# Residuals of the second layer's keys as negated identity products in PSUM, state sums on VectorE and GpSimd

## Chip, core and metric

The kernel runs on one core of a Trainium2 chip. A time is the device time of one launch in microseconds (us); lower is better. The core has TensorE (PE in the profile, PEld its weight loads), VectorE (DVE), ScalarE (ACT), GpSimd (POOL) and SyncE (SP, here the queue that issues DMAs).

## What is computed

Two layers over x (2 x 256 x 256), with a context of 2 x 4096 x 256. Each layer has cross-attention to the context, a recurrent or state-space part and a feed-forward part. The change lies in the state-space part of layer 0, under which the kernel also computes keys and values of layer 1's attention, as they depend on the context alone:

```python
xr = x @ W_in; x_inner, res = jnp.split(xr, 2, axis=-1)
xc = silu(causal_conv4(x_inner) + conv_b)
delta, Bm, Cm = softplus(p[..., 0]), p[..., 1:17], p[..., 17:]   # p = xc @ W_x
h[t] = exp(delta[t] * A) * h[t-1] + delta[t] * Bm[t] * xc[t]     # 16 states n, 512 channels
y[t] = sum_n Cm[t, n] * h[t, :, n]
y = (y + xc * D_param) * silu(res); x = x + y @ W_out

K = ctx @ Wk.T + bk; V = ctx @ Wv.T + bv                         # layer 1, 16 heads of 16
```

## The kernel before

Keys are kept as three bf16 parts whose sum is the f32 key: first part k1 = bf16(k), second k2 = bf16(k - k1), third k3 = bf16(k - k1 - k2). They go to DRAM (`k_parts`) and are loaded again by the attention.

The loop of the state-space stage has 16 slots, n = 2i + s, one for each state. It also has 16 chunks of 512 context rows, and slot n takes chunk n. Every engine has its own in-order queue, written out by hand in `ssm_pe`, `ssm_act`, `ssm_pool` and `ssm_dve`; semaphores order them against each other. `ssm_slots` runs the slots: 14 in a hardware loop of two slots a turn, the last two written out.

In slot n, TensorE spreads row n+1 of B over 128 partitions into PSUM bank 7 (`spread_b`, L1016), projects the chunk to keys of half 0 (L313, f32, bank 4) and to half its values (L322, bank 6), spreads row n of C into bank 7 (`spread_c`, L1024), projects keys of half 1 (bank 5) and the other values, and adds outputs 0 and 1 to the sums in banks 0 and 1 by products with the f32 identity (`y_sum`, L1030). An f32 product of 512 columns shows as two matmuls. Ahead of the loop the same banks are started with xc * D_param (L1009).

ScalarE copies the spread of B (`copy_b`, L1080), computes the decays exp(delta * A) of 512 rows for the four channel groups m (`decays`, L1086, banks 2 and 3), writes first parts of the keys (`kv_act_hi`, L342), copies values (`kv_act_values`, L355, two of 256 columns a half) and writes second parts from the residual (`kv_act_mid`, L360).

VectorE runs four scans over time (L1180), writes the residual k - k1 of each half to SBUF as f32 (`kv_dve`, L385), multiplies the states with C (outputs, L1188, `hc`) and adds output 2 to its sum in SBUF (L1195). GpSimd makes the scans' inputs u * B (L1121), third parts (`kv_pool`, L397) and adds output 3 (L1128). A bank of keys is free for the next chunk once its residual is made (`kv_res`).

SyncE loads the chunk after next when a slot's values are projected (`kv_load_ahead`), and stores six key parts of each chunk, three a half once the third part of that half is made, and one store of values (`kv_store`, L300 and L304). Two store buffers alternate; `kv_act_hi` waits until the stores of the chunk two slots back have landed (`kv_kstored`). After the last stores have landed SyncE loads the weights of the mixing stage (L1701, L1702), and `mix_pe` waits for them ahead of its keep-busy products (L452).

Of the kernel before, what the change touches and what calls it, by code (L numbers as in the profile page):

```python
# [23 lines left out]
NG = H // HG  # L24
# [76 lines left out]
def build(nc, A, out):  # L101
    ctx = ExitStack()
    with ctx:
# [23 lines left out]
        identb = sb("identb", [128, 128], BF16)  # L127
        zsel = sb("zsel", [128, HG], F32)
# [116 lines left out]
        xcd = hc  # L245
# [61 lines left out]
        def kv_pe(e, L, i, s, between=None):  # L307
            c = 2 * i + s + NCH * L
            e.wait_ge(*ctx_sem(L, i, s))
            for half in range(2):  # L310
                e.wait_ge(sem(f"kv_res{half}"), c + 1)
# [33 lines left out]
        def kv_act_values(e, L, i, s, half):  # L345
# [4 lines left out]
            for st in range(2):  # L350
                to, of = kv_value_tile(s, half, st)
                if L == 0:
                    e.activation(kv_own_values(c, half, st), of[:, 0], ACT.Identity)
                    to, of = to[:, 1:NG], of[:, 1:NG]
                e.activation(to, of, ACT.Identity).then_inc(sem("kv_vcopied"), 1)  # L355

        def kv_act_mid(e, L, i, s, half):
            c = 2 * i + s + NCH * L
            e.wait_ge(sem(f"kv_res{half}"), c + 2)
            e.activation(kb(s, half, 1), kres(half), ACT.Identity).then_inc(sem(f"kv_mid{half}"), 1)  # L360

        def kv_act(e, i, s):
# [7 lines left out]
            kv_act_mid(e, 0, i, s, 0)  # L370
            kv_act_values(e, 0, i, s, 1)
            kv_act_mid(e, 0, i, s, 1)

        def kv_dve(e, L, i, s, between=None):
            c = 2 * i + s + NCH * L
            for half in range(2):
# [4 lines left out]
                if L == 0:  # L381
                    e.tensor_tensor(kres(half), PS[:, 4 + half, :], kb(s, half, 0), ALU.subtract)\  # L382
                        .then_inc(sem(f"kv_res{half}"), 1)
                else:
                    e.scalar_tensor_tensor(out=kres(half), in0=PS[:, 4 + half, :], scalar=col(CBK + half),  # L385
                                           in1=kb(s, half, 0), op0=ALU.add, op1=ALU.subtract)\
                        .then_inc(sem(f"kv_res{half}"), 1)
# [5 lines left out]
        def kv_pool(e, L, i, s):  # L393
            c = 2 * i + s + NCH * L
# [579 lines left out]
        def ssm_slots(e, slot):  # L974

            with e.Fori(0, NS // 2 - 1) as i:
# [5 lines left out]
        def ssm_pe(e):  # L982
# [22 lines left out]
            e.wait_ge(sem("c_dve"), 2)  # L1005

            for m_ in range(2):
                e.wait_ge(sem("ssm_xcd"), m_ + 1)
                e.matmul(PS[:, m_, :], identf[:, :], xcd[:, m_, :], start=True, stop=False,  # L1009
                         skip_group_check=True).then_inc(sem(f"ssm_hfree{m_}"), 1)  # L1010
# [16 lines left out]
            def y_sum(n):  # L1027
                for m_ in range(2):
                    e.wait_ge(sem("ssm_hc"), 4 * n + m_ + 9)
                    e.matmul(PS[:, m_, :], identf[:, :], hc[:, m_, :], start=False, stop=True,  # L1030
                             skip_group_check=True).then_inc(sem(f"ssm_hfree{m_}"), 1)

            def slot(i, s, more=True):
# [3 lines left out]
                kv_pe(e, 1, i, s, lambda place: spread_c(n, more) if place == 1 else None)  # L1037
                y_sum(n)
# [11 lines left out]
        def ssm_act(e):  # L1050
# [22 lines left out]
            e.wait_ge(sem("c_dve"), 2)  # L1073
# [15 lines left out]
            def slot(i, s, more=True):  # L1089
# [4 lines left out]
                kv_act_hi(e, 1, i, s, 0)  # L1094
                kv_act_values(e, 1, i, s, 0)
                kv_act_hi(e, 1, i, s, 1)
                if more:
                    decays(n + 1, (0, 1))
                kv_act_mid(e, 1, i, s, 0)
                kv_act_values(e, 1, i, s, 1)  # L1100
                kv_act_mid(e, 1, i, s, 1)
# [5 lines left out]
        def ssm_pool(e):  # L1107
# [15 lines left out]
            def slot(i, s, more=True):  # L1123
                if more:
                    inputs(2 * i + s + 1, 1 - s)
                kv_pool(e, 1, i, s)
                e.wait_ge(sem("ssm_hc"), 4 * (2 * i + s) + 12)
                e.tensor_tensor(ysum[3], ysum[3], hc[:, 3, :], ALU.add).then_inc(sem("ssm_hfree3"), 1)  # L1128
# [3 lines left out]
            for name, n in (("ssm_xcd", 2), ("ssm_hfree2", 1), ("ssm_hfree3", 1)):  # L1132
# [872 lines left out]
```

## Time and profile before

| | |
|---|---|
| median of 3 runs | 1303.69 us (1302.53 to 1304.68) |
| the profiled execution | 1303.74 us |
| its span in the trace | 1301.9 us |
| mean granted clock of TensorE | 0.958 of full speed |
| busy: TensorE, VectorE, ScalarE, GpSimd | 93%, 78%, 66%, 50% of the span |
| state-space loop | about 577 to 727 us of the span |

Times in the trace are us from the span's start. Busy shares are means over stages of different kinds, so the stretch of the loop is read by itself. A busy TensorE is not TensorE at its peak. Neighbouring instructions of one engine overlap a little, so the distance between starts is shorter than one's duration.

### The profile page before, as it was taken

To read this page: it belongs to the slowest core of one execution; us is meant where nothing else is said; L and a number is where in the kernel's file an instruction comes from. 1 tells how busy PE (TensorE), PEld (TensorE's weight loads), DVE (VectorE), ACT (ScalarE), POOL (GpSimd) and SP (SyncE) were. 2 spreads that over 40 slices of the span, in tenths; PEclk is the share of its full clock that TensorE was granted. 3 is DMA by queue.
4 is the path that set the end of the run, shared out by engine and by line. 5 is a ranking of instruction groups with operands and counts; after the bars stand their busy time and mean duration, and the time that the engine had idled before them with its cause. 6 is when DMAs were issued, how large, how long until landed. Compare 5 with 4: busy or idle time off the path is not lost.

```text
span 1301.9 us, 25403 instructions
## 1 busy us (share of the span) xinstructions
PE 1217.1 (93%) x8911; PEld 633.8 (49%) x8911; DVE 1018.6 (78%) x2252; ACT 864.2 (66%) x1154; POOL 646.8 (50%) x364
## 2 busy tenths in 40 slices
PE   7989899999999999979999869999999999998886
PEld 3656444444444456526666541344444444445443
DVE  3337799999999992269999759888888888893676
ACT  2434467667767767547777365589898898897623
POOL 2236603323381040019999328377777777775600
PEclk9989899999999999989999985799999999998998
DMA  6888696576555501105666779044354454400000
GB/s 208 268 259 239 189 204 156 136 187 154 134 139 124 100 6 68 42 0 166 206 211 199 186 204 188 12 89 97 71 98 89 78 100 82 85 2 25 1 1 17
DMA packets 98927, 156.82 MB, mean 120 GB/s; under 512 B 9553, under 2 KB 56401, under 8 KB 98305
## 3 DMA queue, kind: packets, MB, share of 16 engines
q1 hardware_dynamic: 95600, 147.65, 45.7%
q10 hardware_dynamic: 3216, 7.71, 2.0%
q8 instruction: 68, 1.11, 0.4%
q14 instruction: 43, 0.34, 0.1%
HBM read 112.37 MB, written 42.95 MB: 119 GB/s over the span
## 4 chain that ended last, share of the span: by engine, by line
PE 79%; DVE 6%; ACT 6%; issue 5%; DMA 2%; POOL 1%; SPq 1%; ACTq 0%; POOLq 0%; DVEq 0%
PE PS L623 17%; PE PS L573 17%; PE PS L604 16%; PE PS L313 9%; PE PS L322 8%; ACT Pz L745 3%; PE PS L1030 2%; ACT Pz L743 1%; PE PS L452 1%; PE PS L597 1%; PE PS L894 1%; DMA v_ones<-Pz 1%; DVE Pz L666 1%; PE PS L887 1%; DVE Kz L1149 1%
## 5 line engine op out<-in xcount | busy, mean ns | idle before, releaser
L745 ACT ACTIVATE Pz<-PS 128x1024 f32<-128x1024 f32 x488 | 475.4, 1020 | 148.8 <-PE PS L604 146.0
L573 PE MATMUL PS<-Kz,Qz 96*128 96x512 bf16 x1024 | 364.6, 399 | 21.1 <-DMA Qz<-q_parts 9.5
L666 DVE CUSTOM_DVE_ANT_0 Pz<-PS,Tz 128x512 bf16<-128x512 f32 x512 | 329.3, 689 | 50.2 <-PE PS L573 49.3
L763 POOL TENSOR_TENSOR Pz<-Pz 128x1024 int32<-128x1024 int32 x128 | 302.4, 2363 | 122.3 <-ACT Pz L745 122.0
L604 PE MATMUL PS<-Qz,Kz 99*128 99x256 bf16 x2048 | 312.8, 275 | 15.6 <-ACT PS L749 9.9
L663 DVE TENSOR_REDUCE mx<-PS 128x1 f32<-128x512 f32 x448 | 289.8, 687 | 22.5 <-PE PS L573 21.8
L623 PE MATMUL PS<-Pz,Vz 128*17 128x256 f32 x4096 | 274.1, 386 | 2.4 <-POOL Pz L763 2.2
L604 PEld LDWEIGHTS PS<-Qz,Kz 99*128 99x128 bf16 x2048 | 189.9, 98 | 140.2 <-issue 46.0
L573 PEld LDWEIGHTS PS<-Kz,Qz 96*128 96x128 bf16 x1024 | 99.2, 98 | 176.8 <-DVE mx L666 74.3
L623 PEld LDWEIGHTS PS<-Pz,Vz 128*17 128x17 f32 x4096 | 94.6, 97 | 137.7 <-issue 70.9
L1215 POOL TENSOR_SCALAR Tz<-Pz 128x1024 bf16<-128x1024 int32 x16 | 58.1, 3630 | 150.7 <-DMA Pz<-in_mask_pieces 150.7
L397 POOL TENSOR_TENSOR Pz<-Pz 128x512 bf16<-128x512 f32 x64 | 74.0, 1165 | 96.3 <-ACT Pz L360 96.3
L749 ACT ACTIVATE PS<-Tz 128x1024 f32<-128x1024 bf16 x96 | 98.7, 1028 | 3.0
L313 PE MATMUL PS<-Tz 128*128 128x512 f32 x128 | 64.7, 630 | 7.4 <-DMA Tz<-in_wv 7.4
L322 PE MATMUL PS<-Tz 128*128 128x256 f32 x256 | 62.7, 389 | 3.7 <-ACT Pz L355 3.7
L313 PE MATMUL PS<-Pz,Kz 128*128 128x512 f32 x128 | 61.9, 606 | 0.0
L382 DVE TENSOR_TENSOR Pz<-PS,Pz 128x512 f32<-128x512 f32 x32 | 22.0, 687 | 49.4 <-ACT Pz L342 49.4
L322 PE MATMUL PS<-Kz,Pz 128*128 128x256 f32 x256 | 60.5, 379 | 0.0
L322 PEld LDWEIGHTS PS<-Tz 128*128 128x128 f32 x256 | 50.1, 196 | 20.4 <-ACT Pz L355 6.9
L322 PEld LDWEIGHTS PS<-Kz,Pz 128*128 128x128 f32 x256 | 48.8, 191 | 20.9 <-issue 15.9
L1121 POOL TENSOR_TENSOR Vz<-Kz,Qz 128x512 f32<-128x512 f32 x32 | 39.7, 1268 | 34.2 <-ACT Qz L1080 34.2
L660 DVE CUSTOM_DVE_ANT_0 Pz<-PS,Tz 128x512 bf16<-128x512 f32 x64 | 43.9, 686 | 12.4 <-PE PS L573 11.9
(232 smaller groups left out, 1304.2 us busy)
## 6 DMA issues: line engine op xcount, KB each, us to landing
k_parts<-Pz SPq DMA_DIRECT2D x192, 128.0 KB
Kz<-k_parts SPq DMA_DIRECT2D x64, 384.0 KB, 4.7
Kz<-k_parts SPq DMA_DIRECT2D x64, 256.0 KB, 5.5
Vz<-v_ones SPq DMA_DIRECT2D x56, 272.0 KB, 6.0
v_ones<-Pz SPq DMA_DIRECT2D x16, 544.0 KB, 3.8
Kz<-k_parts SPq DMA_DIRECT2D x64, 128.0 KB, 5.9
Pz<-in_mask_pieces SPq DMA_DIRECT2D x16, 512.0 KB, 6.9
Pz<-in_ctxT SPq DMA_DIRECT2D x16, 512.0 KB, 3.6
```

What stands on the lines that cost most here:

```text
L313: m = e.matmul(PS[:, 4 + half, :], wk[L][:, k, half * 128:half * 128 + 128], ctxb(L, i, s)[:, k, :], start=(k == 0), stop=(k == KC - 1))
L322: m = e.matmul(PS[:, 6, st * D:st * D + D], ctxb(L, i, s)[:, k, t * 128:t * 128 + 128], wv[L][:, k, :], start=(k == 0), stop=(k == KC - 1))
L397: e.tensor_tensor(kb(s, half, 2), kres(half), kb(s, half, 1), ALU.subtract)\
L573: e.matmul(PS[:, unit_bank(L, k, u) if bank is None else bank, :], Qz[0:ROWS, o:o + 128], Kz[b][0:ROWS, hh, c * CH:c * CH + CH], start=Tru ...
L604: m = e.matmul(PS[:, bank, o:o + T], Kz[b][0:KROWS, hh, i * 128:i * 128 + 128], Qz[0:KROWS, q:q + T], start=(L == 0 or i % 2 == 0), stop=T ...
L623: m = e.matmul(PS[32 * hh:32 * hh + VW, 6, 0:T], Vz[:, b, o:o + VW], probs(i)[:, hh * T:hh * T + T], start=(i == 0), stop=(i == NT - 1), s ...
L663: e.tensor_reduce(to, ps, AX.X, ALU.max).then_inc(sem("at_seen"), 1)
L666: e.tensor_tensor_reduce(junk[:, u % 3, :], ps, masks[:, tt, c * CH:c * CH + CH], 1.0, LOWEST, ALU.add, ALU.max, to).then_inc(sem("at_seen ...
L745: m = e.activation(probs(i), PS[:, 2 * (i % 2):2 * (i % 2) + 2, :].rearrange("p a n -> p (a n)"), ACT.Exp)
L749: e.activation(PS[:, 2:4, :].rearrange("p a (h t) -> p (a h) t", h=2), maskTs[:, i + 2:i + 3, :].broadcast_to([128, HG, T]), ACT.Identity)\
L763: e.tensor_tensor(to, to, shown[:, i // 2:i // 2 + 1, :].broadcast_to([128, HG, T]), ALU.mult)\
L1215: e.tensor_scalar(maskall[:, p * 1024:p * 1024 + 1024], maski[p % 2], 0.0, MASKED, ALU.is_equal, ALU.mult).then_inc(sem("mask_done"), 1)
```

## The change

In the loop, the residuals of layer 1's keys are no longer computed by VectorE and GpSimd. `lessb`, minus the identity in bf16, is made once. After ScalarE has written a part, TensorE adds its product with `lessb` to the bank of the keys (`kv_pe_less`), so that the bank holds the residual without bias, and ScalarE reads the next part from the bank (`kv_act_rest`, second and third). A bank is free for the next chunk when the third part is read (`kv_lo`). The second and third part of half 1 are finished in the next slot. The two value copies of a half become one of 512 columns.

The identity products of the state sums go, ahead of the loop too. VectorE starts all four sums with xc * D_param and adds outputs 0 and 1, in banks 0 and 1; GpSimd adds outputs 2 and 3 in SBUF. The first two slots are written out ahead of the hardware loop, which now has 12. The other hunks drop the argument L from `kv_dve`, `kv_pool` and `kv_act_mid`, now used by layer 0 alone.

```diff
@@ -125,6 +125,7 @@
         wo_pad = sb("wo_pad", [128, NG, D], F32)
         identf = sb("identf", [128, 128], F32)
         identb = sb("identb", [128, 128], BF16)
+        lessb = sb("lessb", [128, 128], BF16)
         zsel = sb("zsel", [128, HG], F32)
         onesf = sb("onesf", [128, 128], F32)
         bcself = sb("bcself", [96, 32], F32)
...
@@ -308,7 +308,7 @@
             c = 2 * i + s + NCH * L
             e.wait_ge(*ctx_sem(L, i, s))
             for half in range(2):
-                e.wait_ge(sem(f"kv_res{half}"), c + 1)
+                e.wait_ge(sem(f"kv_lo{half}" if L else f"kv_res{half}"), c + 1)
                 for k in range(KC):
                     m = e.matmul(PS[:, 4 + half, :], wk[L][:, k, half * 128:half * 128 + 128], ctxb(L, i, s)[:, k, :],
                                  start=(k == 0), stop=(k == KC - 1))
@@ -347,17 +347,33 @@
             if half == 0:
                 e.wait_ge(sem(f"kv_vstored{s}"), 16 * (i + NCH // 2 * L + 1))
             e.wait_ge(sem("kv_vps"), 2 * c + 1 + half)
-            for st in range(2):
+            if L:
+                to = vb(s).rearrange("p g (t h w) -> p g t h w", t=4, w=VW)[:, :, 2 * half:2 * half + 2, :, 0:DH]
+                of = PS[:, 6, :].rearrange("p (t g h d) -> p g t h d", t=2, g=NG, d=DH)
+                e.activation(to, of, ACT.Identity).then_inc(sem("kv_vcopied"), 2)
+            for st in range(0 if L else 2):
                 to, of = kv_value_tile(s, half, st)
                 if L == 0:
                     e.activation(kv_own_values(c, half, st), of[:, 0], ACT.Identity)
                     to, of = to[:, 1:NG], of[:, 1:NG]
                 e.activation(to, of, ACT.Identity).then_inc(sem("kv_vcopied"), 1)
 
-        def kv_act_mid(e, L, i, s, half):
-            c = 2 * i + s + NCH * L
+        def kv_act_mid(e, i, s, half):
+            c = 2 * i + s
             e.wait_ge(sem(f"kv_res{half}"), c + 2)
             e.activation(kb(s, half, 1), kres(half), ACT.Identity).then_inc(sem(f"kv_mid{half}"), 1)
+
+        def kv_pe_less(e, i, s, half, part):
+
+            e.wait_ge(sem(f"kv_{('hi', 'mid')[part]}{half}"), 2 * i + s + NCH + 1)
+            e.matmul(PS[:, 4 + half, :], lessb[:, :], kb(s, half, part), start=False, stop=(part == 1),
+                     skip_group_check=True).then_inc(sem(f"kv_res{half}"), 1)
+
+        def kv_act_rest(e, i, s, half, part):
+
...
                 e.wait_ge(sem(f"kv_lo{half}"), c + 1)
-                if L == 0:
-                    e.tensor_tensor(kres(half), PS[:, 4 + half, :], kb(s, half, 0), ALU.subtract)\
-                        .then_inc(sem(f"kv_res{half}"), 1)
-                else:
-                    e.scalar_tensor_tensor(out=kres(half), in0=PS[:, 4 + half, :], scalar=col(CBK + half),
-                                           in1=kb(s, half, 0), op0=ALU.add, op1=ALU.subtract)\
-                        .then_inc(sem(f"kv_res{half}"), 1)
+                e.tensor_tensor(kres(half), PS[:, 4 + half, :], kb(s, half, 0), ALU.subtract)\
+                    .then_inc(sem(f"kv_res{half}"), 1)
                 if between:
                     between(1 + half)
             if between:
                 between(3)
 
-        def kv_pool(e, L, i, s):
-            c = 2 * i + s + NCH * L
+        def kv_pool(e, i, s):
+            c = 2 * i + s
             for half in range(2):
                 e.wait_ge(sem(f"kv_mid{half}"), c + 1)
...
@@ -973,7 +984,9 @@
 
         def ssm_slots(e, slot):
 
-            with e.Fori(0, NS // 2 - 1) as i:
+            slot(0, 0, first=True)
+            slot(0, 1)
+            with e.Fori(1, NS // 2 - 1) as i:
                 slot(i, 0)
                 slot(i, 1)
...
@@ -1002,12 +1015,7 @@
             m.then_inc(sem("ssm_bcps"), 1)
             e.wait_ge(sem("ssm_dt"), 1)
             e.wait_ge(sem("ssm_bcp"), 3)
-            e.wait_ge(sem("c_dve"), 2)
-
-            for m_ in range(2):
-                e.wait_ge(sem("ssm_xcd"), m_ + 1)
-                e.matmul(PS[:, m_, :], identf[:, :], xcd[:, m_, :], start=True, stop=False,
-                         skip_group_check=True).then_inc(sem(f"ssm_hfree{m_}"), 1)
+            e.wait_ge(sem("c_dve"), 3)
 
             def spread_b(n):
 
...
-            def y_sum(n):
-                for m_ in range(2):
-                    e.wait_ge(sem("ssm_hc"), 4 * n + m_ + 9)
-                    e.matmul(PS[:, m_, :], identf[:, :], hc[:, m_, :], start=False, stop=True,
-                             skip_group_check=True).then_inc(sem(f"ssm_hfree{m_}"), 1)
-
-            def slot(i, s, more=True):
+            def slot(i, s, first=False, more=True):
                 n = 2 * i + s
                 if more:
                     spread_b(n + 1)
-                kv_pe(e, 1, i, s, lambda place: spread_c(n, more) if place == 1 else None)
-                y_sum(n)
+
+
+                def between(place):
+                    if place == 0 and not first:
+                        kv_pe_less(e, *((i, 0) if s else (i - 1, 1)), 1, 1)
+                    if place == 1:
+                        spread_c(n, more)
+                        kv_pe_less(e, i, s, 0, 0)
+                    if place == 2:
+                        kv_pe_less(e, i, s, 0, 1)
+                    if place == 3:
+                        kv_pe_less(e, i, s, 1, 0)
+
+                kv_pe(e, 1, i, s, between)
+                if not more:
+                    kv_pe_less(e, i, s, 1, 1)
 
             spread_b(0)
...
@@ -1070,7 +1086,7 @@
             e.activation(tmp, tmp2, ACT.Ln, bias=1.0).then_inc(sem("ssm_ln"), 1)
             table_of(e, ACT.Exp)
             e.wait_ge(sem("ssm_dt"), 1)
-            e.wait_ge(sem("c_dve"), 2)
+            e.wait_ge(sem("c_dve"), 3)
 
             e.wait_ge(sem("ssm_azero"), 1)
 
@@ -1086,19 +1102,24 @@
                     e.activation(v3(abar[m_])[:, :, 1:T], v3(dt)[:, :, 1:T], ACT.Exp,
                                  scale=acoef[:, bass.ds(n * DC + m_, 1)]).then_inc(sem("ssm_abar"), 1)
 
-            def slot(i, s, more=True):
+            def slot(i, s, first=False, more=True):
                 n = 2 * i + s
                 if more:
                     copy_b(n + 1, 1 - s)
                 decays(n, (2, 3))
                 kv_act_hi(e, 1, i, s, 0)
+                if not first:
+                    kv_act_rest(e, *((i, 0) if s else (i - 1, 1)), 1, 2)
                 kv_act_values(e, 1, i, s, 0)
+                kv_act_rest(e, i, s, 0, 1)
                 kv_act_hi(e, 1, i, s, 1)
                 if more:
                     decays(n + 1, (0, 1))
-                kv_act_mid(e, 1, i, s, 0)
+                kv_act_rest(e, i, s, 0, 2)
                 kv_act_values(e, 1, i, s, 1)
-                kv_act_mid(e, 1, i, s, 1)
+                kv_act_rest(e, i, s, 1, 1)
+                if not more:
+                    kv_act_rest(e, i, s, 1, 2)
 
             copy_b(0, 0)
...
@@ -1120,17 +1141,17 @@
                     e.wait_ge(sem("ssm_hc"), 4 * n + m_ + 1)
                     e.tensor_tensor(dbx[s][:, m_, :], uu[:, m_, :], Bc[s], ALU.mult).then_inc(sem("ssm_bfree"), 1)
 
-            def slot(i, s, more=True):
+            def slot(i, s, first=False, more=True):
                 if more:
                     inputs(2 * i + s + 1, 1 - s)
-                kv_pool(e, 1, i, s)
-                e.wait_ge(sem("ssm_hc"), 4 * (2 * i + s) + 12)
-                e.tensor_tensor(ysum[3], ysum[3], hc[:, 3, :], ALU.add).then_inc(sem("ssm_hfree3"), 1)
+                for m_ in range(2, DC):
+                    e.wait_ge(sem("ssm_hc"), 4 * (2 * i + s) + m_ + 9)
+                    e.tensor_tensor(ysum[m_], ysum[m_], hc[:, m_, :], ALU.add).then_inc(sem(f"ssm_hfree{m_}"), 1)
 
             inputs(0, 0)
 
-            for name, n in (("ssm_xcd", 2), ("ssm_hfree2", 1), ("ssm_hfree3", 1)):
-                e.wait_ge(sem(name), n)
+            for m_ in range(DC):
+                e.wait_ge(sem(f"ssm_hfree{m_}"), 1)
             ssm_slots(e, slot)
 
...
@@ -1150,9 +1171,9 @@
                                                op0=ALU.mult, op1=ALU.add).then_inc(sem("ssm_conv"), 1)
 
             for m_ in range(DC):
-                to, done = (xcd[:, m_, :], "ssm_xcd") if m_ < 2 else (ysum[m_], f"ssm_hfree{m_}")
+                e.wait_ge(sem("ssm_xr"), 2 * DC)
                 e.wait_ge(sem("ssm_xc"), m_ + 1)
-                e.tensor_scalar(to, xc[:, m_, :], col(CD + m_), None, ALU.mult).then_inc(sem(done), 1)
+                e.tensor_scalar(ysum[m_], xc[:, m_, :], col(CD + m_), None, ALU.mult).then_inc(sem(f"ssm_hfree{m_}"), 1)
 
             e.wait_ge(sem("ssm_bcps"), 1)
...
@@ -1187,12 +1208,14 @@
                     e.wait_ge(sem(f"ssm_hfree{m_}"), n + 1)
                     e.tensor_tensor(hc[:, m_, :], dbx[s][:, m_, :], PS[:, 7, :], ALU.mult).then_inc(sem("ssm_hc"), 1)
 
-            def slot(i, s, more=True):
-                work = {0: scans, 1: outputs}
-                kv_dve(e, 1, i, s, lambda place: work[place](2 * i + s, s) if place in work else None)
-                e.wait_ge(sem("ssm_hc"), 4 * (2 * i + s) + 11)
-                e.wait_ge(sem("ssm_hfree2"), 2 * i + s + 1)
-                e.tensor_tensor(ysum[2], ysum[2], hc[:, 2, :], ALU.add).then_inc(sem("ssm_hfree2"), 1)
+            def slot(i, s, first=False, more=True):
+                n = 2 * i + s
+                scans(n, s)
+                outputs(n, s)
+                for m_ in range(2):
+                    e.wait_ge(sem("ssm_hc"), 4 * n + m_ + 9)
+                    e.wait_ge(sem(f"ssm_hfree{m_}"), n + 1)
+                    e.tensor_tensor(ysum[m_], ysum[m_], hc[:, m_, :], ALU.add).then_inc(sem(f"ssm_hfree{m_}"), 1)
 
             ssm_slots(e, slot)
...
@@ -1291,7 +1314,7 @@
                     m = e.matmul(PS[:, m_, :], wkey[:, c, m_ * 128:m_ * 128 + 128], xk[:, c, :],
                                  start=(c == 0), stop=(c == KC - 1))
                 m.then_inc(sem("mix_k"), 1)
-            e.wait_ge(sem("kv_res1"), 2 * NCH + 1)
+            e.wait_ge(sem("kv_lo1"), 2 * NCH + 1)
             e.wait_ge(sem("ssm_hc"), 4 * NS + 8)
             for r in range(RT):
...
+            kv_dve(dve, 0, 1)
             ln_dve(dve, 0)
-            kv_dve(dve, 0, 1, 0)
+            kv_dve(dve, 1, 0)
             q_dve(dve, 0)
-            kv_dve(dve, 0, 1, 1)
+            kv_dve(dve, 1, 1)
             dve.wait_ge(sem("ld_small"), 16 * 7)
             dve.tensor_copy(bcsel[:, :], bcself[:, :]).then_inc(sem("c_dve"), 1)
+            dve.tensor_scalar(lessb[:, :], identf[:, :], -1.0, None, ALU.mult).then_inc(sem("c_dve"), 1)
 
             mark(dve.tensor_scalar(cols[:, CNR:CNR + 4], cols[:, CMR:CMR + 4], -1.0, 1.0, ALU.mult, ALU.add))
```

## Rows read from the trace of the kernel before

**Rows 1.** Busy time of each engine in two stretches (us, and instructions), granted clock, DMA share.
```profile
577.00:585.00 8.00, 7.00 (x11) 2.49 (x12) 5.06 (x9) 2.99 (x5) 3.87 (x4) 0.57 0.00 0
...
640.00:660.00 20.00, 20.00 (x69) 12.34 (x68) 19.67 (x25) 14.36 (x29) 18.84 (x17) 1.00 0.62 200
```
**Rows 2.** Chain that ended last, state-space loop: start, us, what.
```profile
592.48 1.72 PE PS L313 x4
...
648.45 1.73 PE PS L322 x8
650.18 0.22 PE PS L1024
...
653.84 1.72 PE PS L1030 x4
...
718.86 1.72 PE PS L313 x4
...
722.52 1.73 PE PS L313 x4
```
**Rows 3.** Timeline, one slot, ScalarE and a projection: start, us, idle before in brackets.
```profile
650.24 1.88 PE L313 MATMUL PS<-Pz,Kz 128*128 128x512 f32 x4
...
652.15 0.69 ACT L342 ACTIVATE Pz<-PS,cols 128x512 bf16<-128x512 f32 x1 [1.28 <-PE PS L313]
652.74 1.29 ACT L1086 ACTIVATE PS<-Kz,acoef 128x510 f32<-128x510 f32 x2
...
653.96 0.61 ACT L360 ACTIVATE Pz<-Pz 128x512 bf16<-128x512 f32 x1
...
654.48 0.64 ACT L355 ACTIVATE Pz<-PS 128x256 f32<-128x256 f32 x2
...
655.01 0.63 ACT L360 ACTIVATE Pz<-Pz 128x512 bf16<-128x512 f32 x1
...
655.91 0.60 ACT L1080 ACTIVATE Qz<-PS 128x512 f32<-128x512 f32 x1 [0.27 <-PE PS L1016]
```
**Rows 4.** Timeline, the same slot, VectorE.
```profile
650.46 0.73 DVE L385 SCALAR_TENSOR_TENSOR Pz<-PS,cols,Pz 128x512 f32<-128x512 f32 x1
...
651.10 2.47 DVE L1188 TENSOR_TENSOR OT<-Kz,PS 128x512 f32<-128x512 f32 x4
...
654.15 0.68 DVE L1195 TENSOR_TENSOR Tz<-Tz,OT 128x512 f32<-128x512 f32 x1
...
654.75 2.33 DVE L1180 TENSOR_TENSOR_SCAN Vz<-PS,Vz 128x512 f32<-128x512 f32 x2
...
657.24 2.34 DVE L1180 TENSOR_TENSOR_SCAN Vz<-PS,Vz 128x512 f32<-128x512 f32 x2 [0.16 <-ACT PS L1086]
```
**Rows 5.** Timeline, the same slot, GpSimd.
```profile
649.11 4.96 POOL L1121 TENSOR_TENSOR Vz<-Kz,Qz 128x512 f32<-128x512 f32 x4
...
656.92 1.27 POOL L1128 TENSOR_TENSOR Tz<-Tz,OT 128x512 f32<-128x512 f32 x1
```
**Rows 6.** Timeline, start of the loop.
```profile
577.06 2.71 PE L1009 MATMUL PS<-OT,identf 128*128 128x512 f32 x4 [3.82 <-DVE Kz L1167]
...
577.65 1.89 DVE L1174 TENSOR_TENSOR Kz<-Kz 128x512 f32<-128x512 f32 x3
...
581.13 4.94 POOL L1121 TENSOR_TENSOR Vz<-Kz,Qz 128x512 f32<-128x512 f32 x4 [34.23 <-ACT Qz L1080]
...
581.54 3.61 PE L313 MATMUL PS<-Pz,Kz 128*128 128x512 f32 x4
```
**Rows 7.** Timeline: stores of one slot's keys, and the next write of that buffer.
```profile
656.04 5.00 SPq L300 DMA_DIRECT2D k_parts<-Pz  x6
...
666.91 0.67 ACT L342 ACTIVATE Pz<-PS,cols 128x512 bf16<-128x512 f32 x1
```
**Rows 8.** Timeline: the last stores of keys, and TensorE's next stage.
```profile
726.75 3.84 SPq L300 DMA_DIRECT2D k_parts<-Pz  x6
...
743.24 3.35 PEld L452 LDWEIGHTS PS<-identb 128*128 128x128 bf16 x17 [2.43 <-DMA Pz<-keep_rows]
```

More of the change, by code:

```diff
@@ L244, in build @@
         yg = tile3(K1, 0, DC, R)
-        xcd = hc
         ysum = [PS[:, m_, :] for m_ in range(2)] + \
@@ L355, in kv_act_values @@
                 e.activation(to, of, ACT.Identity).then_inc(sem("kv_vcopied"), 1)
-        def kv_act_mid(e, L, i, s, half):
-            c = 2 * i + s + NCH * L
+        def kv_act_mid(e, i, s, half):
+            c = 2 * i + s
             e.wait_ge(sem(f"kv_res{half}"), c + 2)
             e.activation(kb(s, half, 1), kres(half), ACT.Identity).then_inc(sem(f"kv_mid{half}"), 1)
+        def kv_pe_less(e, i, s, half, part):
[3 more added lines that the diff above has]
+        def kv_act_rest(e, i, s, half, part):
+            e.wait_ge(sem(f"kv_res{half}"), 2 * (2 * i + s) + NCH + 1 + part)
+            e.activation(kb(s, half, part), PS[:, 4 + half, :], ACT.Identity, bias=col(CBK + half))\
+                .then_inc(sem(f"kv_{('hi', 'mid', 'lo')[part]}{half}"), 1)
         def kv_act(e, i, s):
@@ L369, in kv_act, with kv_dve @@
             kv_act_hi(e, 0, i, s, 1)
-            kv_act_mid(e, 0, i, s, 0)
+            kv_act_mid(e, i, s, 0)
             kv_act_values(e, 0, i, s, 1)
-            kv_act_mid(e, 0, i, s, 1)
-        def kv_dve(e, L, i, s, between=None):
-            c = 2 * i + s + NCH * L
+            kv_act_mid(e, i, s, 1)
+        def kv_dve(e, i, s, between=None):
+            c = 2 * i + s
             for half in range(2):
@@ L391, in kv_dve @@
                 between(3)
-        def kv_pool(e, L, i, s):
-            c = 2 * i + s + NCH * L
+        def kv_pool(e, i, s):
+            c = 2 * i + s
             for half in range(2):
@@ L1737, in _ @@
             pool.wait_ge(sem("c_pool"), 3)
-            kv_pool(pool, 0, 0, 0)
+            kv_pool(pool, 0, 0)
             ln_pool(pool, 0)
-            kv_pool(pool, 0, 0, 1)
+            kv_pool(pool, 0, 1)
             with pool.Fori(1, 4) as i:
                 for s in range(2):
-                    kv_pool(pool, 0, i, s)
+                    kv_pool(pool, i, s)
             pool.wait_ge(sem("q_stored"), 3 * 16)
@@ L1746, in _ @@
                 for s in range(2):
-                    kv_pool(pool, 0, i, s)
+                    kv_pool(pool, i, s)
                     pool.wait_ge(sem("kv_lo1"), 2 * i + s + 2)
@@ L1805, in _ @@
             mark(dve.memset(col(51), -ROUND))
-            kv_dve(dve, 0, 0, 0)
+            kv_dve(dve, 0, 0)
             dve.wait_ge(sem("bias_ps"), 1)
@@ L1815, in _ @@
             ln_half(dve, 0, 1)
-            kv_dve(dve, 0, 0, 1)
+            kv_dve(dve, 0, 1)
             ln_dve(dve, 0)
-            kv_dve(dve, 0, 1, 0)
+            kv_dve(dve, 1, 0)
             q_dve(dve, 0)
-            kv_dve(dve, 0, 1, 1)
+            kv_dve(dve, 1, 1)
             dve.wait_ge(sem("ld_small"), 16 * 7)
             dve.tensor_copy(bcsel[:, :], bcself[:, :]).then_inc(sem("c_dve"), 1)
+            dve.tensor_scalar(lessb[:, :], identf[:, :], -1.0, None, ALU.mult).then_inc(sem("c_dve"), 1)
             mark(dve.tensor_scalar(cols[:, CNR:CNR + 4], cols[:, CMR:CMR + 4], -1.0, 1.0, ALU.mult, ALU.add))
@@ L1829, in _ @@
                 for s in range(2):
-                    kv_dve(dve, 0, i, s)
+                    kv_dve(dve, i, s)
             for i in range(4, 8):
                 for s in range(2):
-                    kv_dve(dve, 0, i, s, early_units(at_dve_unit, dve, i, s, (0, 2, 5, 6, 8)))
+                    kv_dve(dve, i, s, early_units(at_dve_unit, dve, i, s, (0, 2, 5, 6, 8)))
             dve.wait_ge(sem("kv_vcopied"), 4 * NCH + 2)
```

## Prediction

> **What bounds the kernel now.** I read the profile from coarse to fine: busy time by stretches, then the chain that ended last inside the state-space loop, then each engine's timeline inside one slot, then the two ends of the loop. The first of these shows four engines loaded at once in the loop: in 20 us TensorE is busy for all 20.00, VectorE 19.67, GpSimd 18.84 and ScalarE 14.36, at granted clock 1.00 [rows 1]. The chain says which of them decides: inside the loop it never leaves TensorE [rows 2]. Per slot it holds two key projections of 1.72 us, two value projections of 1.73, two bf16 spreads of 0.22 (one row stands) and one group of two identity products of 1.72, which is 9.06 us. The first half of the keys of slot 1 to the same of slot 15 is 592.48 to 718.86, so 126.38 us for 14 slots, 9.03 each. TensorE's queue has no hole. VectorE is next behind: its one idle stretch per slot is 0.16 us [rows 4].
>
> **What the change removes and adds, by engine and slot.** I use start-to-start distances, since neighbouring instructions overlap.
>
> TensorE loses the identity products, 1.72 us. It gains four bf16 products of 512 columns. The nearest row is the spread, also bf16 and 512 columns, at 0.22 [rows 2]: 0.88. Its work becomes 9.06 - 1.72 + 0.88 = 8.22.
>
> VectorE now has four scans, two residuals, four outputs, one sum. Two scans and a wait of 0.16 take 654.75 to 657.24, so 2.33 the pair, 4.66 in all. A residual takes 0.64 (650.46 to 651.10); the outputs and the other residual 3.05 (651.10 to 654.15), so the outputs 2.4; the sum 0.60 (654.15 to 654.75) [rows 4]. Two residuals go (-1.3) and one sum comes (+0.6): 8.9 becomes 8.2. The two sums now read and write PSUM; the outputs already read PSUM at the same price, so I add nothing.
>
> GpSimd has four inputs, two third parts and one sum at 1.23 (four inputs in 4.96, the last at full length of 1.27, are 1.23 apart) [rows 5]. The third parts go and one sum comes: 6 x 1.23 = 7.4. Not a bound.
>
> ScalarE: copy of B 0.5 (0.60 less the overlap of 0.1 of its neighbours), key part from PSUM 0.59 (652.15 to 652.74), decay 0.61 (two in 1.22), second part from SBUF 0.52, value copies 0.53 for a pair [rows 3]. The new value copy, one of 512 columns instead of two of 256, lies between 0.5 (the copy of B) and 0.53; I take 0.53. Second part now comes from PSUM with a bias (0.59 like the first), and the third part is new on this engine (0.59). The sum is 0.50 + 4 x 0.61 + 6 x 0.59 + 2 x 0.53 = 7.54. As a load that is no bound either.
>
> So a count of work says 8.22 a slot. But the keys' three parts are now a ladder between TensorE and ScalarE: bank of half 0 is free for the next slot only when ScalarE has read the third part from it, and in ScalarE's queue that read stands behind the first part of half 1 and two decays. I walk that ring. Start of the keys of half 0: 1.72; subtraction of the previous slot's second part 0.22; values 1.73; spread of C 0.22; subtraction 0.22; so keys of half 1 start at 4.11 and end at 5.83. A projection's result is there 0.16 after its time in the queue (1.88 busy [rows 3] against 1.72 [rows 2]), and the waiting first part starts 0.03 later (650.24 + 1.88 = 652.12 against 652.15 [rows 3]): ScalarE starts the first part of half 1 at 6.03, then two decays, and the third part of half 0 at 6.03 + 0.59 + 1.22 = 7.84. It ends 0.68 later, at 8.52, and TensorE needs a handover and a weight load before it restarts, about 0.2: **8.72**. TensorE then idles some 0.5 a slot. A second ring goes the other way: from the start of that third part, ScalarE runs values 0.53 (after its own 0.59), second part 0.59, copy of B 0.5, decays 1.22, first part 0.59, third part of half 1 0.68, handover 0.2, to the next keys of half 1, then 1.72 + 0.2 + 0.59 + 1.22 back: 4.9 + 3.73 = 8.62. Two rings within 0.1 of each other will sometimes add up, so I take 8.75.
>
> Bounds. Below: handovers that cost nothing and ScalarE parts at 0.52 (the SBUF form) give 8.5. Above: inside the loop VectorE and ScalarE wait 0.16 for each other, not 0.04 [rows 4]; 0.12 more at two handovers, and 0.04 for a weight load out of cover, gives 9.0.
>
> Does moving the residuals suit the engines? A part on ScalarE costs 0.59 and a residual on VectorE 0.64 [rows 3, 4], so neither engine is cheap. The Trainium skill, ScalarE: Activation LUTs, section Rules for kernel authors, tells the author to give plain adds to VectorE, not ScalarE, as that is up to about three times faster in bf16. No row here shows that for f32 out of PSUM. By it a residual would have cost VectorE some 0.2, and its relief would be 0.4 less 0.6 for the sum, a loss; by the rows it is 1.3 less 0.6, and the sum stays by the rows.
>
> **Before the loop.** Two f32 identity products go ahead of the first spread (577.06, 2.71 us at low clock) [rows 6]. The first copy of B comes 2.5 us earlier, but GpSimd's inputs wait for the four products of dt, the last three of which run 577.65 to 579.54; so GpSimd starts at 579.6, not 581.13, a gain of 1.5. TensorE starts the first keys at 579.0, not 581.54, and they take 3.4 at half clock (3.61 drained [rows 6]). The granted clock was 0.57 from 577 to 585 [rows 1], after an idle TensorE; if it rises at the same moment, the values run 2.5 us at half clock and 0.5 at full, to 585.4; spread and subtraction, half 1 starts at 585.85. From there to the first ring's restart is 1.72 + 0.2 + 0.59 + 1.22 + 0.68 + 0.2 = 4.6: keys of slot 1 at 590.45 against 592.48, gain 2.0. Without the identity products TensorE has less activity there; if the clock rises 2 us later the gain is 1.0; at best it is 2.5.
>
> **After the loop.** In the last slot the way from keys of half 0 to the end of keys of half 1 is 5.83 instead of 5.40 (718.86 to 724.26), a loss of 0.4. The stores of the last keys then wait for parts. Before, six stores start at 726.75 and end 3.84 later, 6.3 after the end of the keys [rows 8]. After: values 1.95, value copy, second part, subtraction, third part bring the last part to about 4.5; three stores of 0.64 end at 6.4. Loss 0.1. The next stage waits for a load behind these stores (the DMA ended TensorE's idle time ahead of the keep-busy products) [rows 8], so the shift goes on in full.
>
> **Outside it.** In the first layer only a 128x128 negation on VectorE is added, beside idle time; the last wait of the mixing stage changes to a part that is long made; both nothing. SyncE's stores of half 1 leave later in the slot, see the rivals.
>
> **Sum.** 14 x 8.75 = 122.5 against 126.38: 3.9. With 2.0 - 0.4 - 0.1: 5.4 us. The profiled execution was 1303.74 (span 1301.9), the median of three runs 1303.69, so both give **1298.3**. A change under 0.2%, 2.6 us, can't be told from none.
>
> **Rivals.**
> Work alone decides: 14 x 8.22 = 115.1, gain 11.3 + 1.5, 1290.9. For it: every engine's sum is under 8.3. Against: the ring, which only more banks or another order would open. 5%.
>
> The ring is at its upper bound or beyond (9.0 to 9.1): gain 0 to 2, about 1302.5. For it: each of the added waits stands in an ordered queue, the 0.16 handovers, two rings close together. 16% with cases in which the early stage gives back its gain.
>
> The other side, slower: late stores. The first part of slot n+2 overwrites the store buffer of slot n. In the new order the last part of half 1 is ready only in slot n+1, then three stores 1.9, landing L, then first part 0.59 and third part 0.68: 3.25 + L per slot. It decides from L = 5.5 and is slower than before from L = 5.9 (slot 9.13, where 14 slots eat the rest). The trace bounds L: six stores end issuing at 661.04, and the buffer is written again at 666.91 without a DMA wait, so L is at most 5.87 [rows 7]. At L = 6.3, by crowding, the slot is 9.55 and the time 1309.6. 6%.
>
> Also slower: the clock. TensorE gets a hole of 0.5 in each slot where it had none. One stretch like 577 to 585 [rows 1] costs about 4 us of TensorE time; two of them in the loop give 1306. It decides from one and a half. Against it: the hole is far shorter than the 3.8 us of idleness ahead of 577. The Trainium skill, TensorE: Matmul & The Clock Gate, section A second HAM failure mode: psum-queue depth-cycling, reports that short idle times between groups of matmuls can make the clock swing. By that rule this change would lose; the loop before has no such hole, so no row speaks on it. 5%.
>
> **How the numbers follow.** Forecast, with its slot of 8.5 to 8.98: 68%. Work alone 5%, so faster 0.73; same 0.16; slower 0.11. Low end: slot 8.5 and 2.5 ahead of the loop, -9.4, 1294.3. High end: slot 9.0 and 1.0 ahead, -0.9, 1302.8. Some 84% lie inside; the end above stays because the upper bound of the ring reaches it.
>
> **What the profile will show.** Right: slots of 8.65 to 8.85, TensorE idle once a slot ahead of the keys of half 0, released by ScalarE; no identity products; VectorE with about 0.5 idle a slot. First keys of slot 1 near 590.5. Wrong: that idle time released by a DMA (stores), TensorE idle nowhere (work alone), a granted clock under 1.00 between 600 and 700, or a span of 14 slots over 126 us.

## The result, and the profile after

The changed kernel took 1294.37 us in the median of six runs (1290.53 to 1296.88), the kernel before 1303.86 in its six (1302.53 to 1308.37). The ratio is 0.9919, with a 95% interval of 0.9899 to 0.9939, so the change gives 7.9 to 13.2 us. Two later sessions gave 0.9930 (0.9900 to 0.9959) and 0.9938 (0.9914 to 0.9962). I had forecast a gain of 5.4 us (1298.3). The direction and the ring that bounds the loop held, but the size was too small: the three ratios mean 8.1 to 10.6 us. The median lies at the low end of my range, 1294.3, and the first ratio puts the time at 1293.1, just under it. Two terms of the sum were too small, the loop (3.9 forecast, 5.1 measured) and the start (2.0, 2.7), and whether the further 1 to 3 us of the ratios exist stays open.

The profiled execution took 1295.67 us, with a span of 1293.8 against 1301.9, 8.1 less. Busy time per stretch, in the columns of [rows 1], for the start of the loop and 20 us of its middle:

```profile
577.00:585.00 8.00, 5.92 (x13) 3.19 (x14) 6.47 (x10) 3.44 (x6) 4.29 (x4) 0.58 0.00 0
...
640.00:660.00 20.00, 19.42 (x72) 11.81 (x72) 19.01 (x25) 17.83 (x31) 17.52 (x15) 1.00 0.67 216
```

ScalarE went from 14.36 to 17.83 of 20 us, all other engines fell, and TensorE now has holes. The chain that ended last shows one slot (start, us, what), to be laid beside [rows 2]:

```profile
633.91 1.98 PE PS L313 x4
635.89 0.22 PE PS L369
636.11 1.73 PE PS L322 x8
637.83 0.22 PE PS L1032
638.05 0.22 PE PS L369
638.27 1.73 PE PS L313 x4
...
641.22 0.68 ACT PS L1102
641.90 0.61 ACT Pz L375
642.55 1.98 PE PS L313 x4
```

Before, the chain never left TensorE. Now it leaves it after the keys of half 1, passes ScalarE's decays (L1102) and the third part of half 0 (L375), and comes back at the next keys of half 0. That is the first ring of the prediction. It takes 8.65 us, in every slot after the first two. The timeline of the same slot (idle time before in brackets), beside [rows 3, 4]:

```profile
640.02 0.69 ACT L342 ACTIVATE Pz<-PS,cols 128x512 bf16<-128x512 f32 x1 [0.92 <-PE PS L313]
640.61 1.29 ACT L1102 ACTIVATE PS<-Kz,acoef 128x510 f32<-128x510 f32 x2
...
641.83 0.67 ACT L375 ACTIVATE Pz<-PS,cols 128x512 bf16<-128x512 f32 x1
...
642.55 0.30 PEld L313 LDWEIGHTS PS<-Pz,Kz 128*128 128x128 f32 x2 [0.69 <-ACT Pz L375]
...
644.78 2.34 DVE L1201 TENSOR_TENSOR_SCAN Kz<-PS,Kz 128x512 f32<-128x512 f32 x2 [0.50 <-ACT PS L1102]
...
645.72 0.71 ACT L375 ACTIVATE Pz<-PS,cols 128x512 bf16<-128x512 f32 x1
...
646.76 1.88 PE L313 MATMUL PS<-Pz,Kz 128*128 128x512 f32 x4
```

Read it as the ring: ScalarE waits 0.92 for the keys of half 1, then writes the first part (0.59 to the next start), two decays (1.22), the third part (0.67); the weight load of the next keys, whose engine idled 0.69 ahead of it, starts at 642.55, 0.05 after that part's end. VectorE idles 0.50 a slot, as forecast. The last two rows belong to the second ring: its third part ends at 646.43, and the keys of half 1 that it frees start at 646.76, 0.33 later. So the second ring has room, and does not add to the first.

The three profiles of the changed kernel and two of the kernel before, cut at four marks (worked out from their timelines and chains; delta ready is the end of VectorE's L1167, now L1188):

| stretch, us | before | before, 2nd | after | after, 2nd | after, 3rd |
|---|---|---|---|---|---|
| start of the span to delta ready | 577.0 | 575.4 | 578.1 | 578.6 | 577.1 |
| delta ready to the last store of values issued | 153.6 | 153.1 | 146.2 | 146.2 | 146.2 |
| from there to the keep-busy products of the mixing stage | 12.6 | 11.5 | 11.2 | 12.5 | 11.8 |
| from there to the end | 558.7 | 557.3 | 558.3 | 559.6 | 556.8 |

The state-space stage gives 7.2 us and repeats to 0.5. The other three rows scatter by 1.4 to 3.2 over the five profiles. In the last two of them the two kernels' values lie among each other. In the first row the three of the changed kernel lie just above the two of before, but the variants below with the same code up to that mark reach from 575.9 to 578.7, so I can't tell this difference from scatter either.

### The profile page after: what moved, and what is told of

The parts are those of the page before. It is cut to its first block, busy times and chain, and to the rows that moved or that the text cites. A ratio compares the mean times of both kernels' runs of the same rounds, so it can differ in the third digit from the quotient of the medians.

```text
span 1293.8 us, 25302 instructions
## 1 busy us (share of the span) xinstructions
PE 1206.0 (93%) x8907; PEld 626.3 (48%) x8907; DVE 1005.5 (78%) x2237; ACT 880.0 (68%) x1154; POOL 630.0 (49%) x348
## 4 chain that ended last, share of the span: by engine, by line
PE 71%; issue 10%; ACT 8%; DVE 6%; DMA 2%; POOL 2%; SPq 1%; ACTq 0%; POOLq 0%; DVEq 0%
PE PS L634 17%; PE PS L584 17%; PE PS L615 16%; PE PS L313 7%; PE PS L322 4%; ACT Pz L756 3%; ACT Pz L754 1%; PE PS L463 1%; POOL Pz L408 1%; PE PS L608 1%; PE PS L905 1%; ACT PS L1102 1%; DVE Pz L677 1%; ACT Pz L375 1%; DMA k_parts<-Pz 1%
## 5 line engine op out<-in xcount | busy, mean ns | idle before, releaser
L774 POOL TENSOR_TENSOR Pz<-Pz 128x1024 int32<-128x1024 int32 x128 | 302.8, 2366 | 121.6 <-ACT Pz L756 121.2
L408 POOL TENSOR_TENSOR Pz<-Pz 128x512 bf16<-128x512 f32 x32 | 36.9, 1154 | 82.2 <-ACT Pz L364 82.2
```

Source lines behind the costliest of these rows:

```text
L408: e.tensor_tensor(kb(s, half, 2), kres(half), kb(s, half, 1), ALU.subtract)\
L774: e.tensor_tensor(to, to, shown[:, i // 2:i // 2 + 1, :].broadcast_to([128, HG, T]), ALU.mult)\
```

## The experiments

Slots are distances between ScalarE's copies of B in the profile. "Changed" is the kernel after the change.

**The changed kernel again, with a second profile** (no edit).

> The changed kernel again, for a second profile. Theory A (the surplus over my forecast lies in the loop and its start): first keys of slot 1 to those of slot 15 is again 121.2 us (8.66 a slot), and 2.9 us are gained between dt ready and the keys of slot 1. Theory B (the surplus is the luck of one execution: clock steps and landings outside the loop): the loop's 121.2 stays, but the stretch from dt ready to slot 1 and the stretch from the last store of values to the mixing stage's first products (11.2 in the first profile, 12.6 before) differ by a microsecond or more between profiles of the same kernel. Time 1291 to 1297 in both.

Measured: 1297.15 in the median, against 1304.48 for before in that session. Slots 8.65; 146.2 us of the stage as in the first profile. Both theories hold in part: the stage is fixed, and what lies outside it moves. The load ahead of the mixing stage alone went from 5.07 us to 6.37.

**The kernel before again, for a second profile** (no edit).

> The kernel before again, for a second profile. Both theories: loop 126.4 between the keys of slot 1 and slot 15. Theory A: the other stretches repeat to 0.3 us. Theory B: dt ready to slot 1 (15.5), and the last store of values to the mixing stage's products (12.6), differ by a microsecond or more from the first profile.

Measured: 1299.06 in its one run, span 1297.3. It started with TensorE at full clock, and the keys of slot 1 came 12.9 us after delta was ready, against 15.3 in the first profile, 2.4 sooner. The next slot gave 0.85 of that back (9.89 between keys of half 0, where the later ones have about 9.04), and the way from the keys of slot 15 to the last store of values another 1.1 (13.0 for 11.9). The stage took 153.1. The chain (start, us, what) of the second profile of before has:

```profile
575.41 1.98 PE PS L1009 x4
```

The same products took 2.71 in the first profile [rows 6], and 1.98 here. So the level of TensorE's clock at the start of the loop differs between executions of one kernel. The low level costs the kernel before 2.4 us at the keys of slot 1, and only 0.5 by the end of the stage (153.6 less 153.1). A gain that is measured at the start of the loop is therefore not yet a gain of the stage.

**Only the keys' half** (state sums 0 and 1 again by identity products, ahead of the loop too).

```diff
 kv_pe(e, 1, i, s, between)
+y_sum(n)          # two f32 identity products, as before
...
-for m_ in range(2):        # VectorE: sums 0 and 1
+for m_ in range(2, 3):     # VectorE: sum 2; GpSimd: sum 3
```

> Only the keys' half of the change: residuals by TensorE and ScalarE, state sums 0 and 1 again by identity products on TensorE (sum 2 on VectorE, 3 on GpSimd), the two seeds ahead of the loop too. Theory 1 (each engine's sum of work plus the ring decides): TensorE has 8.22 + 1.72 = 9.94 us of work a slot, no hole, 14 slots 139.2 against 126.4, time about 1317. Rival (the keys' half brings the gain, the sums' half is neutral): slot 9.0 or below, time 1303 or less.

Measured: 1315.22 against 1304.48, ratio 1.0076 (1.0054 to 1.0098), slower. Slot 9.91, TensorE without a hole: busy time by engine (columns of [rows 1])

```profile
640.00:660.00 20.00, 20.00 (x71) 11.96 (x70) 15.71 (x19) 15.57 (x27) 13.39 (x11) 1.00 0.59 188
```

TensorE's sum of 9.94 is right to 0.03, so 0.22 is a fair price for one subtraction.

**Only the sums' half** (keys as before, no identity products, ahead of the loop neither).

```diff
-y_sum(n)
...
+for m_ in range(2, DC):    # GpSimd: sums 2 and 3 (VectorE: 0 and 1)
+    e.wait_ge(sem("ssm_hc"), 4 * (2 * i + s) + m_ + 9)
+    e.tensor_tensor(ysum[m_], ysum[m_], hc[:, m_, :], ALU.add)
```

> Only the sums' half: sums 0 and 1 on VectorE, 2 and 3 on GpSimd, keys as before with residuals on VectorE and third parts on GpSimd. Theory 1: VectorE has 4.66 + 1.3 + 2.4 + 1.2 = 9.55, GpSimd 4 x 1.23 + 2 x 1.16 + 2 x 1.23 = 9.7 plus what it waits for second parts (0 to 0.6), so slot 9.7 to 10.3 although TensorE has only 7.3; the start saves 2; time 1311 to 1320. Rival (TensorE is the bound and its relief of 1.72 brings the gain): slot 8.9 or less, time under 1302.

Measured: 1308.80 against 1304.48, ratio 1.0029 (1.0012 to 1.0047), slower too. Slot 9.37 by ScalarE's copies, less than my 9.7:

```profile
640.00:660.00 20.00, 16.92 (x56) 9.66 (x55) 20.00 (x26) 14.47 (x30) 20.00 (x17) 1.00 0.61 191
```

VectorE and GpSimd have no hole, TensorE has 3 us of them in 20. VectorE's turn is the 9.37. GpSimd's is longer, 9.60, as the scans' inputs of two slots show:

```profile
641.00 4.95 POOL L1115 TENSOR_TENSOR Kz<-Kz,Qz 128x512 f32<-128x512 f32 x4
...
650.59 4.95 POOL L1115 TENSOR_TENSOR Vz<-Kz,Qz 128x512 f32<-128x512 f32 x4
```

So GpSimd falls behind by 0.2 a slot, and the lag is paid after the loop: from the keys of slot 15 to the last store of values it takes 17.7 us, against 11.9 before, and the stage 159.2 against 153.6. Each half alone makes the kernel slower, because it moves work to an engine that is already full, to TensorE in the first half, to VectorE and GpSimd in the second. Only together do they relieve all three, at the cost of ScalarE, which had room.

**The decays ahead of the wait.**

```diff
+if more:
+    decays(n + 1, (0, 1))
 kv_act_hi(e, 1, i, s, 1)
-if more:
-    decays(n + 1, (0, 1))
 kv_act_rest(e, i, s, 0, 2)
```

> The change with one move in ScalarE's queue: the two decays of the next state stand ahead of the first part of half 1, where ScalarE waited 0.92 us a slot for the projection, instead of behind it. Theory 1 (the ring through ScalarE sets the 8.65 of a slot: projection of half 1, first part, two decays, third part of half 0, projection of half 0): the ring loses 1.22 and the engines' own work decides, TensorE 8.22, VectorE 8.2, so a slot is 8.22 to 8.40, 14 slots 115 to 117.6, and the time 3.5 to 6 us below the changed kernel. Rival (VectorE, GpSimd or the stores set 8.65): slot stays 8.6 to 8.7, time as the changed kernel.

Measured: 1290.39 against 1294.08 for the changed kernel in the same session, ratio to before 0.9909 (0.9886 to 0.9931). Slots 8.20 and 8.47 in turn, 8.33 in the mean, and 4.6 us less in 14. TensorE is almost full again:

```profile
640.00:660.00 20.00, 19.99 (x74) 12.29 (x73) 19.60 (x24) 18.24 (x32) 17.38 (x15) 1.00 0.72 232
```

The 0.11 that is left above its sum of 8.22 is a wait in every other slot, for the third part of half 1. It ends at 643.79, and the keys of half 1 start 0.05 later:

```profile
643.11 0.68 ACT L375 ACTIVATE Pz<-PS,cols 128x512 bf16<-128x512 f32 x1
...
643.84 1.98 PE L313 MATMUL PS<-Pz,Kz 128*128 128x512 f32 x4
```

The instructions are the same ones as in the changed kernel; only the place of two in one queue differs. So the order in ScalarE's queue, not the load of any engine and not the stores, set the 8.65.

**The third part ahead of the decays.**

```diff
 kv_act_hi(e, 1, i, s, 1)
+kv_act_rest(e, i, s, 0, 2)
 if more:
     decays(n + 1, (0, 1))
-kv_act_rest(e, i, s, 0, 2)
```

> The change with another move: the third part of half 0 ahead of the two decays. Theory 1: the first ring loses 1.22 too, but the decays still stand behind the wait for the projection, and so in the second ring (third part of half 0, decays, values, second part, copy of B, decays, first and third part, projection of half 1, first part), which is then 8.3 to 8.6: a slot of 8.3 to 8.6, gain over the changed kernel 0.7 to 4.9 us, less than the other move gives. Rival: 8.65 as before.

Measured: 1291.33, ratio 0.9907 (0.9884 to 0.9931). Slots 8.48 and 8.56, 8.52 in the mean. As expected, the first ring opens and the second takes over 0.13 below it, so this move brings less per slot than the other. The medians of the two moves can't be told apart.

**An extra copy inside the ring, and one beside it.**

```diff
 kv_act_hi(e, 1, i, s, 1)
+e.activation(tmp, dt, ACT.Identity)     # extra_in_ring: here
```
```diff
+e.activation(tmp, dt, ACT.Identity)     # extra_beside: here
 kv_act_hi(e, 1, i, s, 1)
```

> The changed kernel with one ScalarE copy of 512 columns more in each slot (dt into an unused tile, result not used), between the first part of half 1 and the two decays, so inside the ring. Theory 1 (the ring is the bound): every slot grows by the copy's distance, 0.5 to 0.6, from 8.65 to 9.15 to 9.25. Rival (ScalarE has some 0.9 us of idle time a slot and takes it up): slot 8.65 to 8.75.

> The same extra copy, but ahead of the first part of half 1, where ScalarE waited 0.92 a slot for the projection. Theory 1: the wait shrinks to 0.3 to 0.4 and the slot stays 8.65. Rival (ScalarE's load, not its order, decides): the slot grows by 0.5 as in the other place.

Measured, one run each: 1304.17 and 1292.92. Inside, the copies of B stand 9.17 apart, 0.52 more; one place earlier, 8.64. Timelines of the two, inside first:

```profile
646.38 0.61 ACT L1096 ACTIVATE Qz<-PS 128x512 f32<-128x512 f32 x1
...
655.55 0.61 ACT L1096 ACTIVATE Qz<-PS 128x512 f32<-128x512 f32 x1
```
```profile
638.15 0.69 ACT L342 ACTIVATE Pz<-PS,cols 128x512 bf16<-128x512 f32 x1 [0.40 <-PE PS L313]
...
641.58 0.61 ACT L1096 ACTIVATE Qz<-PS 128x512 f32<-128x512 f32 x1
...
650.22 0.61 ACT L1096 ACTIVATE Qz<-PS 128x512 f32<-128x512 f32 x1
```

In the second one ScalarE's wait for the keys shrank from 0.92 to 0.40 and paid for the copy. The same work costs 0.52 a slot or nothing, by its place in the queue.

**The value copies in two again.**

```diff
-if L:                        # one copy of 512 columns
+if False:
...
-for st in range(0 if L else 2):
+for st in range(2):          # two copies of 256
```

> The changed kernel with the value copies as before, two of 256 columns a half. Theory 1: 0.03 more a half on ScalarE and neither copy in the ring that binds, slot 8.65. Rival (the merged copy is what made room on ScalarE): slot 8.75 or more.

Measured: 1295.11 in one run, slots 8.65. This part of the change is worth nothing here.

**The seeds' place filled again.**

```diff
+for m_ in range(2):
+    e.matmul(PS[:, 6, :], identf[:, :], xc[:, m_, :], start=True, stop=True,
+             skip_group_check=True)
 spread_b(0)
```

> The change with two f32 identity products (of xc, into a free bank, results unused) again ahead of the first spread of B, where the kernel before had its seeds. Theory 1 (the seeds' removal gives some 2 us at the start): first copy of B comes 2.5 us later after dt, the keys of slot 1 1 to 2 us later, the time 1 to 2 us more than the changed kernel, slots 8.65. Rival (the seeds kept TensorE's clock up and cost nothing net): the clock rises earlier in the loop, keys of slot 1 no later than 12.7 us after dt ready, time as the changed kernel.

Measured: 1296.68 against 1294.08, slots 8.65. From delta ready (575.91) the keys of slot 1 start 14.66 later (590.57), against 12.53 in the changed kernel. So two products ahead of the loop cost 2.1 us, and no earlier rise of the clock pays for them.

**The changed kernel a third time**, as the standard of that session.

> The changed kernel a third time, on the chip of the three variants, as their standard, and for a third profile. Loop of 14 slots 121.2 us; stretches outside the loop scatter by a microsecond; time 1291 to 1298.

Measured: 1294.08, slots 8.65, the stage 146.2.

**Best order** (all decays spread early).

```diff
-if more:
-    copy_b(n + 1, 1 - s)
-decays(n, (2, 3))
+decays(n, (2,))
+if more:
+    copy_b(n + 1, 1 - s)
+decays(n, (3,))
...
+if more:
+    decays(n + 1, (0,))
 kv_act_values(e, 1, i, s, 0)
 kv_act_rest(e, i, s, 0, 1)
+if more:
+    decays(n + 1, (1,))
 kv_act_hi(e, 1, i, s, 1)
-if more:
-    decays(n + 1, (0, 1))
```

> The best candidate: the two decays of the next state apart and early (one ahead of the value copy of half 0, one ahead of the first part of half 1), and the copy of B between the two late decays. Theory 1: TensorE's 8.22 a slot is all that is left, slot 8.2 to 8.3, 14 slots 115 to 116, time 5 to 6.5 us below the changed kernel, 0 to 2 below decays_early (8.33 a slot). Rival (the stores of keys bind now, as a slot of 8.2 leaves them 0.5 less): slots of 8.4 or more, TensorE or ScalarE released by a DMA.

Measured: 1290.19 against 1302.74, ratio 0.9903 (0.9886 to 0.9919), faster than the kernel before by 12.6 us. Slots 8.20 in the mean, TensorE's own work:

```profile
640.00:660.00 20.00, 20.00 (x75) 12.51 (x74) 19.90 (x25) 18.72 (x34) 17.65 (x15) 1.00 0.71 227
```

The store rival did not show: no engine is released by a DMA between 620 and 700 us even at 8.20. The copy of B behind a decay makes the second copy 3.5 us later in the first slot, where the decay waits for a scan, but the keys of slot 1 start 12.1 us after delta ready in both kernels, so this costs nothing there. The stage took 139.7 us, against 141.4 with the simpler move and 146.2 in the changed kernel. The medians of the two moves are 0.2 us apart, from two sessions, and can't show the difference of 1.7.

## Why the prediction was too small

**TensorE's sum, 8.22.** Right: the best order runs at 8.20, keys alone at 9.91 against 9.94.

**VectorE and GpSimd.** Right that neither binds. The prices of their instructions were a little high, as the sums' half alone shows, where both are full: VectorE's turn took 9.37 for my 9.55, GpSimd's 9.60 for my 9.7.

**The ring, 8.72, taken as 8.75.** The mechanism, the place of the hole and its releaser are as I wrote. The term mis-sized is the length: 8.65. I set 0.2, for which no row stood, for the way from the third part to the next keys. The weight load begins 0.05 after the part ends, and the projection that restarts takes 0.10 more than one without a hole ahead of it (1.98 instead of 1.88), so the way costs 0.15. The walk along the chain is 6.10 + 0.02 + 0.59 + 1.22 + 0.67 + 0.05 = 8.65. And "two rings within 0.1 of each other will sometimes add up" failed: the second has room. Its way on ScalarE took 4.60 (641.83 to 646.43) instead of my 4.7, as some steps are 0.57 rather than 0.59, and its handover could have been 0.05 like that of the first, not 0.2. Fourteen slots made 121.2, not 122.5: 5.1 instead of 3.9.

**The start, 2.0.** This is the other mis-sized term. The keys of slot 1 start 15.3 us after delta is ready in the kernel before (592.31 less 577.00) and 12.6 in the changed one (590.67 less 578.09), so 2.7 are gained. The 592.48 that I subtracted from is the chain's time, 0.17 behind the start in the timeline, so on equal terms I forecast 1.9. I let the clock rise at the same moment as before. TensorE's timeline and the granted clock (third number from the end) of both kernels, the changed one first:

```profile
578.14 0.61 PE L1024 MATMUL PS<-Tz,bcsel 96*128 96x512 bf16 x1 [3.83 <-DVE Kz L1188]
...
580.07 3.62 PE L313 MATMUL PS<-Pz,Kz 128*128 128x512 f32 x4
583.48 2.00 PE L322 MATMUL PS<-Kz,Pz 128*128 128x256 f32 x8
...
586.13 1.88 PE L313 MATMUL PS<-Pz,Kz 128*128 128x512 f32 x4
```
```profile
583.00:585.00 2.00, 2.00 (x8) 1.36 (x7) 1.99 (x3) 1.14 (x2) 2.00 (x3) 0.82 0.00 0
```
```profile
583.00:585.00 2.00, 2.00 (x4) 0.71 (x3) 2.00 (x3) 0.69 (x1) 2.00 (x3) 0.50 0.00 0
```

In the changed kernel the keys ran at 1.2 GHz and the values already at 2.4, though TensorE had started 1.1 us later; before it was at 1.2 GHz up to 585. So the way from the first keys to those of half 1 took 6.1 us (580.07 to 586.13) instead of my 6.85, which is the 0.8 that I missed. Why the clock rose earlier stays open. Two repeats of the changed kernel agree with the first profile (12.6 each), but of the kernel before the second profile had 12.9, with a gain of only 0.3 at this mark. The filled seeds show that the removal itself is worth 2.1 in the changed kernel, at the keys of slot 1 and in the stage (148.3 against 146.2).

**The end of the loop, -0.4 and -0.1.** Measured from the keys of slot 15 to the last store of values: 12.40 after (711.91 to 724.31) against 11.93 before (718.70 to 730.63), so 0.5 lost, as forecast. The stage as a whole: 5.1 + 2.7 - 0.5, 7.4 with the roundings, in this pair of profiles, against my 5.4. Against the second profile of the kernel before it is 6.0 in the loop, 0.3 at its start and 0.6 at its end, 6.9 in all. How the gain splits thus depends on the clock at the start; the stage as a whole hardly does.

**"The shift goes on in full", and nothing outside.** Not contradicted. The first pair of profiles shows 1.4 us more gained between the last store and the mixing stage, but the repeats span 11.2 to 12.5, so that was chance. The three ratios mean 8.1 to 10.6 us in the whole, the profiles 7.2 in the stage. The intervals of two of the ratios reach down past 7.2 (to 5.3 and 5.0), that of the first ends at 7.9, so I can't say whether the remaining 1 to 3 us exist, and no run shows a place for them.

**The rivals.** Work alone (1290.9) was nearest in number to the runs' low end, but not in mechanism: the slot stayed 0.43 above TensorE's work until the order was changed. Late stores fell: the chunk's stores end issuing at 648.94 and its buffer is written again at 653.79 with no wait, so landing took at most 4.9 us, below the 5.5 from which this rival decides.

```profile
642.77 6.17 SPq L300 DMA_DIRECT2D k_parts<-Pz  x6
...
653.79 0.70 ACT L342 ACTIVATE Pz<-PS,cols 128x512 bf16<-128x512 f32 x1
```

The clock fell as a rival as well: with a hole of 0.4 us in each slot (8.65 less 8.22) the granted clock stayed 1.00 from 600 to 700 us, in all three profiles. The Trainium skill, TensorE: Matmul & The Clock Gate, section A second HAM failure mode: psum-queue depth-cycling, reports swings from short idle times between groups; this trace has a short idle time in each slot, 0.69 us in which no weights are loaded, and no swing. On adds for VectorE rather than ScalarE (the Trainium skill, ScalarE: Activation LUTs, section Rules for kernel authors): a part of 512 f32 out of PSUM goes on every 0.57 to 0.59 us on ScalarE and every 0.64 on VectorE, so for f32 out of PSUM the rule's advantage, which it gives for bf16, did not appear. The two are not the same operation, a copy with a bias and a subtraction of two inputs, and no run here puts both on one engine.

## What to carry to other kernels

When several engines are full, moving work off one of them alone can make the kernel slower; write down the work of every engine per turn of the loop, and look for a change that lowers the highest sums together. Then walk the rings, the loops of waits that lead from an engine back to itself in the next turn: an instruction inside the longest ring costs its whole length, the same instruction in front of a wait costs nothing. Before pricing a change of a few microseconds, look how far two profiles of one kernel lie apart.

## What was not expected of the hardware

The same unchanged kernel ran 1299.1 to 1309.0 us over the sessions, and part of the chance lies in single places. Eight f32 products ahead of the loop took 3.67 us in ten of the fourteen profiles and 5.37 in four, of both kernels, as TensorE's clock stood at 2.4 GHz all along or at 1.2 for a part of them (granted clock 1.00 or 0.63 to 0.69). One load of 128 KB landed in 5.07 to 6.37 us. VectorE's sum with both inputs in SBUF took 0.68 us where GpSimd idled for most of it [rows 4] and 0.95 in the median (up to 1.71) in the second profile of before, where it met GpSimd's work; the changed kernel's sums, with one input in PSUM, took 0.69 throughout.
